# Recurrent attention: the product with the values moved to the head of TensorE's step, and the softmax work moved into one run

## The diff under test

On TensorE the product with the values of segment n-1 goes from third to first place in the step, and the value projection from first to third. The product now waits for the emptying of the values of n+1 instead of n+2; the value projection waits for `outputs(n-1)`, which reads the product from bank c. On VectorE `outputs` goes ahead of `key_rates`, and the four softmax pieces stand in one run ahead of the recalled values and the rotation of the keys. On ScalarE the softmax's exponential goes ahead of the emptying of the projections of n+5.

```diff
@@ ScalarE, step n @@
                 scores_out(n + 3)
+                softmax_exp(n)
...
                 memory_out(n)
-                softmax_exp(n)
                 exponential(n + 5)
@@ VectorE, step n @@
                 elu(n + 4)
+                outputs(n - 1)
                 key_rates(n)
                 known_values(n)
-                outputs(n - 1)
                 new_values(n)
                 if n - 3 in bases:
                     x_affine(bases[n - 3])
                 softmax_max(n)
+                softmax_sub(n)
+                softmax_sum(n)
+                softmax_end(n)
                 recalled_values(n)
                 rotate_keys(n + 4)
-                softmax_sub(n)
-                softmax_sum(n)
                 add_y(n - 2)
-                softmax_end(n)
@@ TensorE, values(k, n) @@
                 o_mem_ready.wait(pe, n - 1)
+                o_ready.wait(pe, n - 1)
                 acc_done.wait(pe, n - 3)
@@ TensorE, sdpa(n) @@
                 pT_ready.wait(pe, n)
-                v_ready.wait(pe, n + 3)
+                v_ready.wait(pe, n + 2)
                 sc_ready.wait(pe, n + 3)
@@ TensorE, step n @@
+                sdpa(n - 1)
+                recall_keys(n)
                 values(n + 2, n)
-                recall_keys(n)
-                sdpa(n - 1)
                 keys(n + 1)
```

## The program it belongs to

```python
scores = einsum('bhnd,bhmd->bhnm', q_s, k_s) * SCALE      # causal within the segment
sdpa = einsum('bhnm,bhmd->bhnd', softmax(where(mask, scores, -inf)), v_s)
mem_out = (elu1(qn_s) @ mem) / (elu1(qn_s) @ z + 1e-6)
out = beta * mem_out + (1.0 - beta) * sdpa
prev_v = (elu1(kn_s) @ mem) / (elu1(kn_s) @ z)
mem = mem + elu1(kn_s).T @ (v_s - prev_v)
z = z + elu1(kn_s).sum(axis=2)
```

## Baseline

| | |
|---|---|
| time, median of 3 runs | 750.78 us (749.86 to 765.02) |
| the profiled execution | 756.17 us, span of its slowest core 754.2 us |
| spans of the cores | 741.9 to 754.2 us, granted clock 0.923 to 0.960 |
| busy over the span | TensorE 86%, VectorE 65%, ScalarE 47%, GpSimd 34% |
| products with the values | 77.2 to 276.8 us from the start of the span |
| 77 to 277 us: busy | TensorE 170.9, VectorE 141.8, ScalarE 87.2, GpSimd 55.1 us; granted clock 0.95 |

### Its profile

One profiled execution on the slowest core, in us unless ns is written; L12 is line 12 of the kernel. 1 busy time (PEld: TensorE's weight loads), 2 busy tenths in 40 slices (PEclk: granted clock), 3 DMA queues, 4 the chain that ended last, 5 costly groups with the idle time before them and its releaser, 6 DMA issues. The chain is left out here.

```text
span 754.2 us, 19816 instructions; the slowest of 8 cores (741.9 to 754.2 us)
## 1 busy us (share of the span) xinstructions
PE 646.2 (86%) x8323; PEld 519.2 (69%) x8323; DVE 487.2 (65%) x1066; ACT 354.4 (47%) x763; POOL 256.2 (34%) x275
## 2 busy tenths in 40 slices
PE   3568789979987877988967899998899989699997
PEld 2557678768876766867755556676756667588886
DVE  3667776866776746798785665565376563474854
ACT  3555544644542314533422477743487744535221
POOL 2456434233231003332346166614055630233000
PEclk9868789999999987999999999999999999887888
DMA  8433211321220007600000000000000050000000
GB/s 195 109 87 74 57 44 46 75 71 46 63 55 3 18 1 200 237 2 0 1 1 0 1 2 1 1 1 1 0 1 2 2 173 1 1 1 1 29 0 29
DMA packets 12440, 30.79 MB, mean 41 GB/s; under 512 B 1984, under 2 KB 6848, under 8 KB 11584
## 3 DMA queue, kind: packets, MB, share of 16 engines
q1 hardware_dynamic: 12352, 29.53, 14.6%
HBM read 19.03 MB, written 2.10 MB: 28 GB/s over the span
## 5 line engine op out<-in xcount | busy, mean ns | idle before, releaser
L1728 POOL TENSOR_TENSOR c_prob<-c_prob,c_inv 128x512 f32<-128x512 f32 (+1 forms) x48 | 44.5, 931 | 82.0 <-DVE c_inv L2096 81.8
L1882 ACT ACTIVATE c_prob<-c_s_ps,c_nmax 128x256 f32<-128x256 f32 (+1 forms) x128 | 56.4, 447 | 31.5 <-DVE c_nmax L2088 31.2
L2088 DVE TENSOR_REDUCE c_nmax<-c_s_ps 128x2 f32<-128x512 f32 (+1 forms) x64 | 39.8, 623 | 43.7 <-PE c_s_ps L2356 43.5
L1008 POOL TENSOR_TENSOR a_swap<-a_swap,a_consts 128x512 f32<-128x512 f32 x16 | 25.6, 1598 | 123.2 <-DMA a_swap<-a_raw 123.0
L76 PE MATMUL a_w_ps<-a_xT_hi,a_wqk_hi 128*128 128x256 f32 x128 | 42.6, 333 | 9.6 <-ACT a_raw L1062 6.3
L1465 PE MATMUL a_w_ps<-a_v,a_pT 32*32 32x64 f32 x1024 | 21.3, 241 | 22.0 <-ACT a_v L1039 19.4
L77 PE MATMUL a_w_ps<-a_xT_hi,a_wqk_lo 128*128 128x256 f32 x128 | 39.3, 307 | 0.0
L78 PE MATMUL a_w_ps<-a_xT_lo,a_wqk_hi 128*128 128x256 f32 x128 | 39.2, 306 | 0.0
L2373 PE MATMUL c_t_ps<-c_consts,c_prob 128*128 128x128 f32 x224 | 38.4, 287 | 0.0
L76 PEld LDWEIGHTS a_w_ps<-a_xT_hi,a_wqk_hi 128*128 128x128 f32 x128 | 28.2, 220 | 12.2 <-issue 7.5
L1894 ACT COPY c_pT<-c_t_ps 128x512 f32<-128x512 f32 (+1 forms) x64 | 34.2, 534 | 4.8 <-PE c_ab_ps L2392 4.8
(11 more groups left out here) (393 smaller groups left out, 2174.9 us busy)
## 6 DMA issues: line engine op xcount, KB each, us to landing
a_swap<-a_raw SPq DMA_DIRECT2D x64, 128.0 KB, 2.4
b_wgu_raw<-ffn_wgu_d SPq DMA_DIRECT2D x9, 256.0 KB, 2.9
a_wqk_raw<-attn_wqk_d SPq DMA_DIRECT2D x4, 512.0 KB, 7.5
c_w_raw<-attn_w SPq DMA_DIRECT2D x2, 1024.0 KB, 16.6
d_wgu_raw<-ffn_wgu_d SPq DMA_DIRECT2D x1, 2048.0 KB, 10.5
b_wd_raw<-ffn_wd_d SPq DMA_DIRECT2D x1, 1152.0 KB, 7.7
a_wv_raw<-attn_wv_d SPq DMA_DIRECT2D x2, 512.0 KB, 13.7
a_wo_raw<-attn_wo_d SPq DMA_DIRECT2D x2, 512.0 KB, 4.9
```

What stands on the lines that cost most here:

```text
L1008: nc.gpsimd.tensor_tensor(q_sw, q_sw, table(sin), ALU.mult)
L1728: return eng.tensor_tensor(p, p, inv[:, n % 4].unsqueeze(2).to_broadcast([P, 2, KB])[:, :, keys_], ALU.mult)
L1882: last = nc.scalar.activation(prob[:, n % 4, h, keys_of(i)], s_ps[:, n % 2, h, keys_of(i)], ACT.Exp, bias=nmax[:, n % 4, h:h + 1], accum_o ...
L2088: nc.vector.tensor_reduce(nmax[:, n % 4], s_ps[:, n % 2, :, keys_of(i)], AX.X, ALU.max, negate=True).then_inc(max_ready, 1)
```

## On the chip

The kernel now needs 4.4% more time.

The changed kernel takes 782.2 us (778.99 to 789.44), the kernel before 750.2 us in the same runs: ratio 1.044, 95% interval 1.0389 to 1.0491. It is 32 us slower; 771 us was forecast. Each time is a median over fast executions only: now and then the cores of one die show a lower clock and the time is some per cent longer, as once with the softmax alone moved (814 us) and once with the short fill (812 us).

The account below looks back on a forecast made before the run. The prediction took TensorE to set the pace in the recurrent attention, about 200 of the 750 us. Adding 18 us (1.2 us a step, 15 steps) and 2 us for the clock, it gave 771 us, between 751 and 790.

Parts of the forecast that it names:

- The old wait: TensorE's product of probabilities and values waits for ScalarE to empty the values' bank, 19.4 us over 13 steps; claimed to go.
- A new wait: TensorE's value projection waits for VectorE's addition behind the elu pass: a gap of 2 to 3 us, 1.2 us more a step.
- the forecast's own two steps: Recurrent attention: a step with an output projection ahead, keys' transposes 0.75 us later; the next step, 1 us left.
- the old gap: TensorE's gap in a recurrent attention step before the change, put at 1.4 us, claimed to become 2 to 3 us.
- The 18 us: Added time in the recurrent attention stage: 1.2 us a step, times 15 steps.
- The clock: Longer gaps can lower TensorE's clock in the recurrent attention: 2 us added, up to 15 more at the range's top.
- The softmax is roughly hidden in VectorE's wait: Recurrent attention: the softmax moves into VectorE's wait for the recall, its costs there roughly hidden; no time added.
- 18 + 2 us: Total added time: 18 us from later steps in the recurrent attention and 2 us for TensorE's lower clock.
- The other side: Elu on VectorE runs early, the new wait falls under half a microsecond: about 735 us; faster by over 2% 0.08.
- where 0.9 was put in: In the next step about 0.9 of 1.85 us comes back, softmax work no longer standing ahead on ScalarE and VectorE.

Follow-up runs that it names:

- short fill: The changed kernel with idle products ahead of the value projection in odd steps alone (18, or 10 in steps with a shorter gap): 775.1 us, ratio 1.0333.

## Looking back

### Why the prediction was right in direction and short in size

**The main cause.** The change makes TensorE's value projection wait until VectorE has added the product with the values into the output tile, and ahead of that addition VectorE's queue holds `o_low` (the low part of the transposed outputs), which waits for ScalarE, and the elu pass. TensorE idles 22.9 us there (19.8 + 3.1) and runs at a lower clock behind the gaps. With only the addition moved ahead of `o_low` and elu the kernel took 765.8 us instead of 782.2, so this place of the addition makes 16 of the 32 us; the kernel before takes 750 us. Taking the recalled values early on top of that brought 759.5 us, and 10 us remain. With TensorE's new order alone, and the softmax where it was, the kernel also took 782.2 us, but there the product waited 35.2 us for its late probabilities and the projection only 4.0 us for the addition, so that run shows what the order costs and not that this wait makes all of it.

**The old wait goes: right.** It was said that the product would no longer wait for ScalarE's copy of the values (19.4 us in 13 steps). That row is gone, and the product starts 3.5 us earlier in a step (3.23 us after the memory update instead of 6.73).

**A new wait takes its place: right, and near in size, in part by luck.** The addition was put behind the elu pass, with a gap of 2 to 3 us ahead of the value projection, and the keys' transposes 1.2 us later per step. The measured gap was 3.03 us in the step that was read, and 1.07 us in a step with an output projection ahead. The keys' transposes start 1.73 us later in the mean; 0.55 of that are that the projection itself takes 2.20 us instead of 1.65, and 1.2 us are left, which is the number forecast. But the forecast's own two steps give 0.75 and 1 us, not 1.2, and the old gap that it calls 1.4 us is 19.4 / 13 = 1.5. In the first of these steps the transposes came 0.52 us later (9.06 us after the update instead of 8.54), in the second 1.11 (9.64 instead of 8.53), and 0.52 where idle products kept the clock up (9.05). The mean is made up by steps of a kind that the forecast did not read, as those after updates 4, 8 and 10, where the transposes came 1.2 to 2.4 us later. The 18 us were also this 1.2 times 15 steps; the eleven steps measured hold 25 of the 30 us, at 2.3 us a step, and the end of the stage the rest.

**The clock: mis-sized.** It entered with 2 us in the centre. In the changed kernel, behind the 3.03 us gap, the keys' transposes took 1.05 us (granted clock 0.66 over 178 to 182 us), and behind the 1.07 us gap 0.60 us (granted clock 1.00 over 163 to 166 us). The slower value projections alone make 0.55 us a step, 6 us over eleven steps. Idle products in the gap (matmuls that change no result and leave every wait in place) brought the granted clock from 0.90 to 0.97 and the period of two steps that nothing else disturbed from 16.6 to 15.3 us, 1.3 us a gap. The whole kernel gained 7 us by them (782.2 to 775.1), but part of this can be the stalls inside the recall, which fell on the cores read from 6.8 to 0.8 us. Full is 2.4 GHz and the lower level 1.2 GHz in "TensorE: Matmul & The Clock Gate" of the Trainium skill, section "What's actually happening", which says that the throttled clock is the default state and activity releases it; the trace agrees in that with the gap filled the granted clock from 77 to 230 us was 0.97.

**"The softmax is roughly hidden in VectorE's wait": wrong, and this is the step that failed.** VectorE did have some 2.9 us of idle time ahead of the recalled values in the kernel before. But the run in one piece waits in its middle for ScalarE's exponential, which in turn stands behind the scores of the same step. In one step of the changed kernel that is 3.49 us:

```profile
147.25 1.06 DVE L1262 TENSOR_TENSOR a_prob<-a_s_all,a_smax 128x256 f32<-128x256 f32 x1
151.79 0.42 DVE L1268 TENSOR_REDUCE a_ssum<-a_prob 128x8 f32<-128x256 f32 x1 [3.49 <-ACT a_prob L1075]
```

In such a step the late recalled values (`a_rq`, then `a_o_mem`) cost TensorE little, at most 0.8 us, since it has other work. They cost time in the last steps of the stage, where no work of later segments is left to hide them. There TensorE waits for the whole run, of which only 0.48 us are waiting for ScalarE:

```profile
288.28 0.42 DVE L1262 TENSOR_TENSOR a_prob<-a_s_all,a_smax 128x256 f32<-128x256 f32 x1
289.19 0.42 DVE L1268 TENSOR_REDUCE a_ssum<-a_prob 128x8 f32<-128x256 f32 x1 [0.48 <-ACT a_prob L1075]
...
290.54 0.45 DVE L1279 STREAM_TRANSPOSE a_pT<-a_prob 128x256 f32<-128x256 f32 x1
290.91 0.13 DVE L1228 TENSOR_SCALAR a_rq<-a_w_ps 128x8 f32<-128x8 f32 x1
...
292.25 1.11 PE L1479 MATMUL a_w_ps<-a_consts,a_o_tok 128*128 128x128 f32 x4 [3.36 <-DVE a_o_mem L1231]
```

TensorE waits 10.8 us for the recalled values over the stage, 3.9 before, and 6.8 of the 10.8 are the last two waits. The softmax in one run alone, with TensorE's order as before, took 756.9 us, 8 us more than before, with the period of the steady steps unchanged (14.30 us, 14.25 before); in the kernel with the early addition, taking the recalled values ahead of the softmax's sum brought 765.8 down to 759.5 us.

**The sum.** 18 + 2 us were forecast, 32 came. The two terms behind the difference are the clock (1.3 us a long gap, 6 us or more over the stage, instead of 2) and the recalled values (6 to 8 us instead of nothing). They overlap with the main wait and with each other, so they are not to be added to the last microsecond.

**The other side.** The strongest way to a faster kernel was that elu would run early and the new wait shrink below half a microsecond. Elu did run earlier, 5.33 us after the update in the mean instead of 5.86, and in the second of the two steps read 1.2 us earlier, where 0.9 was put in; but `o_low`, ahead of it, waits for ScalarE, and the new wait stayed at 1.07 to 3.03 us in the steps read. Where the wait was removed by hand the kernel still took 765.8 us. That is a net of two things. In the steps after updates 2 and 6 the period was then 13.52 us, against 15.41 and 15.33 before, so the new order can win. In the steps after updates 5 and 7 it was 18.49 and 19.09 us, against 15.58 and 14.57 before, and each of these has a stall of about 2 us inside a recall.

**What is left over.** With the addition early and the recalled values early the kernel still takes 759.5 us, 10 more than before. On the core read its trace has 13.6 us in which TensorE stops in the middle of the 64 rows of a recall with nothing that it is seen to wait for, up to 2.3 us at a time; the changed kernel has 6.8 us of them, the kernel before 1.2. The long ones come after row 36, 39 or 46. In the two kernels with the addition early, whose TensorE programs are the same, the stops fall at the same rows of the same steps, so they belong to the place in the program and not to another engine. The first row below is the longest of them on core 5. The second is from the DMA records of 149.0 to 149.5 us: queue and kind, transfers, MB, share of 16 engines.

```profile
151.57 0.68 PE L1396 MATMUL a_w_ps<-a_mem,a_sT 64*32 64x65 f32 x28 [2.31 <-issue]
```

```profile
q8 instruction: 1, 0.02, 11.8%
```

This transfer of 16,384 bytes of instructions runs from 149.16 to 150.10 us, and TensorE goes on 1.5 us after it. In the traces of all eight kernels, on all cores, 242 such stops in the recall are over 0.5 us long, and every one ends 1.15 to 1.60 us after such a transfer has landed, while the transfers come some 6 us apart in the mean. So the stop is TensorE waiting for its instructions, as far as the traces can show; no run changed the transfers. The stops seem to cost about what they last: in one execution with the early addition, two cores of one die at nearly the same clock (0.952 and 0.949) had these, and took 762.5 and 752.9 us (core 4, then core 5, 71 to 310 us):

```profile
PE a_w_ps L1396 <- issue: 13.2, 9, 3.4
```

```profile
PE a_w_ps L1396 <- issue: 4.3, 6, 1.5
```

"Runtime: NRT & Kernel Launch" of the Trainium skill, section "Instruction fetch mechanics", says that TensorE's instructions are fetched in blocks while it runs, at a cost that is mostly hidden. The trace agrees for the kernel before, with 0.9 to 2.0 us of stops a core; with the addition and the recalled values early they are 8.4 to 14.9 us, which is not hidden. Why these kernels have more of them stays open. That the product and the recall now follow each other as one run of short instructions is my guess, and it can't be the whole reason: the changed kernel with the short fill keeps that order and has at most 1.6 us.

### What to carry to other kernels

When a product is moved ahead of another that shares its bank, ask who must read it out before the next writer may start, and what stands ahead of that reader on its own engine: here one addition of 0.7 us behind two passes made a TensorE gap of 3 us. A run of short passes that goes to another engine and back in its middle holds up all that stands behind it for the whole round trip, so its length is not its busy time. Look for what that costs at the end of a stage too, where no neighbouring work hides it. Price an idle gap by what TensorE does behind it too, with rows of the same work at both clock levels, and weigh a row of waiting that vanishes only against the start of the next work that all engines need, not by its size. When TensorE stops with no releaser in a run of short matmuls, compare the end of the stop with the instruction transfers.

### What the runs showed of the hardware that was not expected

The elu pass on VectorE, with both inputs in SBUF, takes 1.22 us alone and 2.06 us where it begins during a GpSimd pass (changed kernel, core 3):

```profile
125.79 1.26 POOL L1008 TENSOR_TENSOR a_swap<-a_swap,a_consts 128x512 f32<-128x512 f32 x1 [11.84 <-DMA a_swap<-a_raw]
...
126.08 2.06 DVE L1177 SCALAR_TENSOR_TENSOR a_sT<-a_raw,a_expo 128x1024 f32<-128x1024 f32 x1
```

The GpSimd pass ends at 127.05, 0.97 us after elu began, and elu is 0.84 us longer. In that step the value projection came 9.34 us after the update, where 7.66 is the mean. "SBUF — State Buffer" of the Trainium skill, section "Who interferes with whom", says that a VectorE instruction with two SBUF inputs contends with a GpSimd instruction that reads SBUF, and that the order of issue decides which of them blocks; the trace agrees: where elu began first (159.90 us, the GpSimd pass at 159.97) elu took 1.22 us and the GpSimd pass 2.27 instead of 1.26. The moved softmax meets it too: its subtraction, at most 0.42 us before, took 0.71 us in the mean and up to 1.22 in the changed kernel, where it falls beside the rotation of the queries on GpSimd.
